# Gated delta net in one block: convolutions copied out of PSUM first, a space of its own for the inversion, the output projection in the working ring, and a new table of places for every step

## What was changed

- Each convolution block is copied by ScalarE from `conv_ps` into a new SBUF buffer `pre` (128 x 518, two of them). The next block's matmuls wait for that copy; the scaling by the last tap and the three taps of VectorE read `pre`. The output of the SiLU is written over `pre`, so the copy waits until the transposes of the block two earlier have read it.
- The inversion gets SBUF of its own (`inv`), apart from the tokens (`wide`) and the normalised keys (`keys`). The squares of keys and queries move into `keys`. `t.Gam` goes away: only its negative is kept.
- The turning of the scan's output (`turned`) and the output projection (`projected`) leave the `ks` banks and become jobs of the ring. The scan's products no longer wait for them. The residuals signal each half.
- Every mark comes from one table `M`; a unit has 12 marks (13 before), the scan begins at mark 16 (13 before), and the merges of a unit's inverse (marks 14.2 to 15.9) lie among the next unit's convolution blocks.

```diff
--- before.py
+++ after.py
@@ -310,7 +310,20 @@
             first[0] = mark
 
 
-P = 13
+P = 12
+LAG = 16
+M = dict(
+    z_mm=-1, stat_mm=0.02, conv_mm=0, tok_mm=1.5, v_mm=1.5, seg_mm=0.8, seg_step=0.3, key0_mm=4.4,
+    key1_mm=4.45, key2_mm=5.1, kk0_mm=5, kk1_mm=5.05, sel_mm=9.9, x1_mm=14.2, y10_mm=14.6, y11_mm=14.65,
+    x20_mm=15.1, x21_mm=15.15, y20_mm=15.6, y21_mm=15.65, turn0_mm=2.4, turn1_mm=2.45, out_mm=2.9,
+    gate_mm=-0.7, state_mm=0, solve_mm=0.5, update_mm=0.9, z_act=-2.5, stat_act=0.05, conv_in=0.15,
+    conv_init=0.3, conv_silu=1.2, tok_out=1.75, v_out=1.75, squares=1.77, seg_exp=1.05, key0_out=4.65,
+    key1_out=4.7, key2_out=5.35, sel_out=10.15, x1_out=14.45, diagonal=15, x20_out=15.35, x21_out=15.4,
+    y20_out=15.85, y21_out=15.9, gate_silu=-0.4, u_out=0.7, o_out=1.2, turn0_out=2.65, turn1_out=2.7,
+    z_vec=-2.8, l_vec=-2.4, stat_vec=0.3, taps=0.5, norms=3.3, normalise=4, kk0_out=5.25, kk1_out=5.3,
+    flip=13.5, y1_out=14.9, residual=0.15, new_state=1.05, variance=1.6, gated=2, projected=3.15, fixtures=-4,
+    seg_in=0.4, decays=1.6, decay_step=0.7, key_pow=3.4, key_ends=4.1, unit=9.9, substitute=10.2, sub_step=0.2,
+    expand=13.7, o_square=1.4, o_norm=1.8, tail=0)
 HU = 6
 SU = HALF * HU
 PADS = 32
@@ -327,32 +340,33 @@
         ("inverse_T", [128, SU, CK]), ("v", [128, HALF, HU, DV])))
     S = p.sb("state", [128, 2, NP, DV])
...
     aa = p.sb("systems", [128, PADS, CK])
+    pre = p.sb("conv_in", [128, 2, 2, PAD + N])
+    sl = pre[:, :, :, :].rearrange("p b s n -> p b (s n)")[:, :, 0:2 * N].rearrange("p b (c s t) -> p b c s t", c=HALF, s=2)
     ac = p.sb("conv_acc", [128, 2, 2, N])
-    sl = p.sb("conv_silu", [128, 2, HALF, 2, CK])
-    wide = p.sb("wide_work", [128, 3072])
+    wide = p.sb("kq_tokens", [128, 2048])
     keys = p.sb("keys_work", [128, 1536])
+    inv = p.sb("inverse_work", [128, 3072])
     seg = p.sb("seg_rhs", [128, HALF, 2, CK])
     ex = p.sb("decay", [128, 3, HALF, 2, CK])
     ss = p.sb("kq_ss", [128, 2, 2, HALF, 2])
     co = p.sb("kq_coef", [128, 2, 3, HALF, 2])
-    xs = p.sb("x_first", [128, SU, 32])
     ot = p.sb("o_tile", [128, 2, HU, DV])
     osq = p.sb("o_sq", [128, HU, DV])
     oT = p.sb("o_T", [128, HU, 128])
     ov = p.sb("o_var", [128, HU])
     gt = p.sb("gate", [128, HU, DV])
-    yt = p.sb("y_tile", [128, HID])
-    zg, zb, za, ze = (p.sb(n, [128, TILES, NH]) for n in ("zg", "zb", "za", "ze"))
+    yt = osq[:, 0, :]
+    zg, zb, za, ze = (ot[:, 0, k, 0:TILES * NH].rearrange("p (c h) -> p c h", c=TILES) for k in range(4))
 
     tk = wide[:, 0:2048].rearrange("p (n w c h d) -> p n w c h d", n=2, w=2, c=HALF, h=2)
-    sq = wide[:, 2048:3072].rearrange("p (x d) -> p x d", d=DK)
-    ttT, tnT = (wide[:, at:at + 512].rearrange("p (i g) -> p i g", i=BASE) for at in (0, 512))
-    tt32, tn32 = (wide[:, at:at + 768].rearrange("p (g i) -> p g i", g=SU) for at in (1024, 1792))
-    a16 = wide[:, 2560:3072].rearrange("p (i b j) -> p i b j", i=BASE, b=2)
+    sq = keys[:, 0:1024].rearrange("p (x d) -> p x d", d=DK)
     kn, qn, qg = (keys[:, at:at + 512].rearrange("p (c h d) -> p c h d", c=HALF, h=2) for at in (0, 512, 1024))
-    t16 = keys[:, 0:512].rearrange("p (i b j) -> p i b j", i=BASE, b=2)
-    tmp = keys[:, 512:640]
-    x2 = keys[:, 640:1408].rearrange("p (g i) -> p g i", g=SU)
+    a16, t16 = (inv[:, at:at + 512].rearrange("p (i b j) -> p i b j", i=BASE, b=2) for at in (0, 512))
+    tmp = inv[:, 1024:1152]
+    ttT, tnT = (inv[:, at:at + 512].rearrange("p (i g) -> p i g", i=BASE) for at in (0, 1024))
+    tt32, tn32 = (inv[:, at:at + 768].rearrange("p (g i) -> p g i", g=SU) for at in (1536, 2304))
+    xs = inv[:, 768:1536].rearrange("p (g i) -> p g i", g=SU)
+    x2 = inv[:, 0:768].rearrange("p (g i) -> p g i", g=SU)
 
     cv = p.ps("conv_ps", [128, 2, 512])
...
+    def when(g):
+        return LAG + P / HALF * g
+
+    def after(g):
+        return when(g) + (M["tail"] if g >= CHUNKS - HALF else 0.0)
+
     ring = []
     for u in range(UNITS4):
         B = P * u
-        ring += [(B + 0.1, "seg", u, 0), (B + 0.2, "seg", u, 1), (B + 0.605, "seg", u, 2)]
-        ring += [(B + b + 0.9, "tok" if b < 6 else "v", u, b) for b in range(12)]
+        ring += [(B + b + M["tok_mm"], "tok", u, b) for b in range(6)]
+        ring += [(B + b + M["v_mm"], "v", u, b) for b in range(6, 12)]
         for n in range(3):
-            ring += [(B + 2 * n + 3.40, "key", u, 3 * n), (B + 2 * n + 3.45, "key", u, 3 * n + 1),
-                     (B + 2 * n + 3.70, "kk", u, 2 * n), (B + 2 * n + 3.75, "kk", u, 2 * n + 1),
-                     (B + 2 * n + 3.97, "key", u, 3 * n + 2)]
-        ring += [(B + 8.30, "sel", u, 0), (B + 11.30, "x1", u, 0), (B + 11.70, "y1", u, 0), (B + 11.75, "y1", u, 1),
-                 (B + 12.30, "x2", u, 0), (B + 12.35, "x2", u, 1), (B + 12.80, "y2", u, 0), (B + 12.85, "y2", u, 1)]
+            ring += [(B + M["seg_mm"] + M["seg_step"] * n, "seg", u, n)]
+            ring += [(B + 2 * n + M[f"key{k}_mm"], "key", u, 3 * n + k) for k in range(3)]
+            ring += [(B + 2 * n + M[f"kk{r}_mm"], "kk", u, 2 * n + r) for r in range(2)]
+        ring += [(B + M["sel_mm"], "sel", u, 0), (B + M["x1_mm"], "x1", u, 0)]
+        ring += [(B + M[f"y1{m}_mm"], "y1", u, m) for m in range(2)]
+        ring += [(B + M[f"x2{m}_mm"], "x2", u, m) for m in range(2)]
+        ring += [(B + M[f"y2{m}_mm"], "y2", u, m) for m in range(2)]
+    for g in range(CHUNKS):
+        ring += [(after(g) + M[f"turn{j}_mm"], "turn", g, j) for j in range(2)]
+        ring += [(after(g) + M["out_mm"], "out", g, 0)]
     ring.sort()
...
+        elif kind == "turn":
+            eng.wait_ge(oT_done, 2 * u + n + 1)
+        elif kind == "out":
+            eng.wait_ge(y_done, u + 1)
...
-                        yield P * u + b - (2.0 if u == 0 and b == 0 else 0.0)
+                        yield P * u + b + M["conv_mm"] - (2.0 if u == 0 and b == 0 else 0.0)
                         k, start = 12 * u + b, at(u)[0] * CK
                         if k:
-                            pe.wait_ge(conv_done, 3 * k)
+                            pe.wait_ge(conv_in, k)
                         w = weight_block(u, b)
                         for s in range(2):
...
                 o = bank("x1", u, 0)
-                pe.wait_ge(blocks_ok, 2 * (u + 1))
+                pe.wait_ge(blocks_ok, 3 * u + 2)
                 emptied(pe, "x1", u, 0)
...
                 u, c = divmod(g, HALF)
                 ph, K = u % 2, kqT[u % 2]
-                if g:
-                    pe.wait_ge(y_done, g - 1) if g >= 2 else None
-                    pe.wait_ge(o_done, 2 * g)
-                    pe.wait_ge(oT_done, 2 * (g - 1))
-                    pe.wait_ge(S_done, su_count(g - 1))
-                if g == CHUNKS - HALF or g == CHUNKS - 2 * HALF or not c:
+                pe.wait_ge(o_done, 2 * g)
+                pe.wait_ge(S_done, su_count(g - 1))
+                if c == 1 or not c:
                     pe.wait_ge(key_done, 9 * (u + 1))
                 for k in range(3):
...
-                if not fresh(g):
-                    pe.wait_ge(r_done, ks_count(g))
                 pe.wait_ge(g_done, 2 * (g + 1))
                 for r in range(2):
+                    if not fresh(g):
+                        pe.wait_ge(r_done, 2 * ks_count(g) - 1 + r)
                     for k in range(3):
...
-            def turned(g):
+            def turned(g, j):
+                o = bank("turn", g, j)
                 pe.wait_ge(on_ready, g + 1)
-                pe.wait_ge(o_done, 2 * min(g + 2, CHUNKS))
-                for j in range(2):
-                    for k in range(3):
-                        m = pe.transpose(ks[j][:, k * 128:(k + 1) * 128], ot[:, g % 2, 3 * j + k, :], t.ident[:, :])
-                    m.then_inc(oT_ps, 1)
+                emptied(pe, "turn", g, j)
+                for k in range(3):
+                    m = pe.transpose(o[:, k * 128:(k + 1) * 128], ot[:, g % 2, 3 * j + k, :], t.ident[:, :])
+                m.then_inc(oT_ps, 1)
 
             def projected(g):
                 ph = (g // HALF) % 2
+                o = bank("out", g, 0)
                 pe.wait_ge(oT_done, 2 * (g + 1))
+                emptied(pe, "out", g, 0)
                 for h in range(HU):
-                    m = pe.matmul(ks[0][:, 0:HID], oT[:, h, :], t.wo[:, HU * ph + h, :], start=h == 0, stop=h == HU - 1)
+                    m = pe.matmul(o[:, 0:HID], oT[:, h, :], t.wo[:, HU * ph + h, :], start=h == 0, stop=h == HU - 1)
                 m.then_inc(y_ps, 1)
 
             def scan():
                 for g in range(CHUNKS):
                     W = when(g)
-                    yield W
+                    yield W + M["gate_mm"]
+                    gate_products(g)
+                    yield W + M["state_mm"]
                     if not fresh(g):
                         state_products(g)
-                    yield W + 0.1
-                    gate_products(g)
-                    yield W + 0.9
```

(173 more changed lines are left out.)

126 lines of the change are left out of this document (58 added, 68 removed).

## The program it belongs to

```python
def _l2norm(x, eps=1e-06):
    return x * jax.lax.rsqrt(jnp.sum(x * x, axis=-1, keepdims=True) + eps)

def _gated_delta_net(hidden_states, Wq, Wk, Wv, Wg, Wo, conv_q, conv_k, conv_v, Wgk, Wb, b_b, A_log, dt_bias, g_norm_weight):
    b, l, _ = hidden_states.shape                      # 8, 512, 128; NH, DK, DV = (12, 64, 128), 4 taps
    q = jax.nn.silu(_causal_depthwise_conv(hidden_states @ Wq, conv_q))
    k = jax.nn.silu(_causal_depthwise_conv(hidden_states @ Wk, conv_k))
    v = jax.nn.silu(_causal_depthwise_conv(hidden_states @ Wv, conv_v))
    gk = -jnp.exp(A_log) * jax.nn.softplus(hidden_states @ Wgk + dt_bias)
    beta = jax.nn.sigmoid(hidden_states @ Wb + b_b)
    ...
    q = _l2norm(q) * SCALE
    k = _l2norm(k)
    ...
    def step(S, inp):
        qt, kt, vt, bt, gt = inp
        S = S * jnp.exp(gt)[..., None, None]
        kv = jnp.einsum('bhk,bhkv->bhv', kt, S)
        delta = (vt - kv) * bt[..., None]
        S = S + jnp.einsum('bhk,bhv->bhkv', kt, delta)
        ot = jnp.einsum('bhk,bhkv->bhv', qt, S)
        return (S, ot)
    _, os_ = jax.lax.scan(step, S0, (qs, ks_, vs, bs, gs))
    o = jnp.moveaxis(os_, 0, 1)
    g = (hidden_states @ Wg).reshape(b, l, NH, DV)
    var = jnp.mean(o * o, axis=-1, keepdims=True)
    o = o * jax.lax.rsqrt(var + 1e-05) * g_norm_weight
    o = o * g * jax.nn.sigmoid(g)
    return o.reshape(b, l, VD) @ Wo
...
mod = (_silu(L0_c) @ L0_wmod).reshape(L0_c.shape[0], 6, 1, -1)
...
h = _layernorm(x, axis=-1) * (1 + ca) + sa
x = x + ga * _L0_attn_ref(h, ...)                      # the gated delta net above
h = _layernorm(x, axis=-1) * (1 + cb) + sb
x = x + gb * _L0_ffn_ref(h, ...)                       # softmax attention, then shared + top-2 of 8 experts
return x
```

## Baseline

| | |
|---|---|
| time, median of 3 runs | 3676.16 us (3675.26 to 3684.86) |
| profiled execution, its own time | 3677.55 us |
| profiled span | 3675.9 us |
| PE busy (TensorE matmul) | 2647.0 us, 72% |
| PEld busy (weight load, overlaps PE) | 1811.2 us, 49% |
| DVE busy (VectorE) | 1824.4 us, 50% |
| ACT busy (ScalarE) | 1485.8 us, 40% |
| POOL busy (GpSimd) | 1034.5 us, 28% |
| granted TensorE clock, mean | 0.811 |

### Its profile

One profiled execution on the slowest core, in us unless ns is written; L12 is line 12 of the kernel. 1 busy time (PEld: TensorE's weight loads), 2 busy tenths in 40 slices (PEclk: granted clock), 3 DMA queues, 4 the chain that ended last, 5 costly groups with the idle time before them and its releaser, 6 DMA issues. The chain is left out here.

```text
span 3675.9 us, 75863 instructions
## 1 busy us (share of the span) xinstructions
PE 2647.0 (72%) x32319; PEld 1811.2 (49%) x32383; DVE 1824.4 (50%) x3721; ACT 1485.8 (40%) x2225; POOL 1034.5 (28%) x1359
## 2 busy tenths in 40 slices
PE   3677776689567777678946777767894677776789
PEld 1555565326345665532634556653362555665235
DVE  3354463744435446464443644547444365454744
ACT  2344443562234443456233444345523344434552
POOL 2344452100134345210013434430002353443000
PEclk9587887899658778789955978788895688777899
DMA  1000000010000000001000000000100000000010
GB/s 48 2 2 2 2 2 2 1 39 1 13 2 2 2 2 2 2 1 39 1 13 1 2 2 2 2 1 1 39 1 13 2 2 2 2 2 1 1 39 6
DMA packets 34671, 27.33 MB, mean 7 GB/s; under 512 B 4990, under 2 KB 33670, under 8 KB 34310
## 3 DMA queue, kind: packets, MB, share of 16 engines
q1 hardware_dynamic: 34310, 22.23, 2.2%
HBM read 20.13 MB, written 2.10 MB: 6 GB/s over the span
## 5 line engine op out<-in xcount | busy, mean ns | idle before, releaser
L949 DVE SCALAR_TENSOR_TENSOR conv_acc<-conv_ps,taps,conv_acc 128x512 f32<-128x512 f32 x576 | 431.8, 750 | 577.1 <-ACT conv_acc L765 563.3
L499 PE MATMUL work_ps<-ident,conv_silu 128*128 128x128 f32 x768 | 167.4, 357 | 226.8 <-ACT conv_silu L775 188.5
L1518 ACT ACTIVATE probs<-sT_ps 128x1024 f32<-128x1024 f32 x256 | 247.5, 1021 | 80.1 <-PE sT_ps L1481 78.4
L482 PE MATMUL conv_ps<-hT,w_kqv 128*128 128x259 f32 x768 | 278.0, 498 | 0.0
L499 PEld LDWEIGHTS work_ps<-ident,conv_silu 128*128 128x128 f32 x768 | 112.4, 180 | 295.2 <-ACT conv_silu L775 241.5
L1129 POOL TENSOR_TENSOR kq_ss<-kq_ss,minus_half 128x16 f32<-128x16 f32 x48 | 139.2, 2900 | 406.5 <-DVE kq_ss L962 406.5
L509 PE MATMUL work_ps<-ident,keys_work 128*128 128x128 f32 x576 | 116.9, 339 | 124.1 <-DVE keys_work L977 109.5
L1289 DVE TENSOR_REDUCE row_max<-max_ps 128x1 f32<-128x512 f32 x256 | 164.5, 685 | 69.3 <-PE max_ps L1284 68.7
L765 ACT ACTIVATE conv_acc<-conv_ps,taps 128x512 f32<-128x512 f32 x192 | 131.9, 687 | 163.1 <-PE conv_ps L482 161.8
L1690 ACT ACTIVATE gate_silu<-gate_ps 128x512 f32<-128x512 f32 x144 | 85.5, 597 | 264.9 <-PE up_ps L1657 263.7
L775 ACT ACTIVATE conv_silu<-conv_acc 128x512 f32<-128x512 f32 x192 | 120.8, 629 | 173.1 <-DVE conv_acc L949 172.6
(11 more groups left out here) (309 smaller groups left out, 6019.5 us busy)
## 6 DMA issues: line engine op xcount, KB each, us to landing
gate_up_w<-in_L_ffn_e_gate SPq DMA_DIRECT2D x4, 1024.0 KB, 5.5
gate_up_w<-in_L_ffn_e_up SPq DMA_DIRECT2D x4, 1024.0 KB, 7.9
down_w<-in_L_ffn_e_down SPq DMA_DIRECT2D x8, 512.0 KB, 9.8
x<-in_L_attn_hidden_states SPq DMA_DIRECT2D x8, 256.0 KB, 4.2
out<-h_ffn SPq DMA_DIRECT2D x16, 128.0 KB, 2.5
w_kqv<-in_L_attn_Wv SPq DMA_DIRECT2D x1, 768.0 KB
wg<-in_L_attn_Wg SPq DMA_DIRECT2D x1, 768.0 KB
wo<-in_L_attn_Wo SPq DMA_DIRECT2D x1, 768.0 KB
```

The lines of the kernel that those rows point to most:

```text
L482: m = pe.matmul(cv[:, s, 0:PAD + N], t.w[:, w * 128:(w + 1) * 128], t.hT[:, s, start:start + PAD + N], start=True, stop=True)
L499: m = pe.transpose(o[:, c * 128:(c + 1) * 128], sl[:, b % 2, c, :, :].rearrange("p s t -> p (s t)"), t.ident[:, :])
L949: ve.scalar_tensor_tensor(out=ac[:, b % 2, :, :], in0=cv[:, :, j:j + N], scalar=t.taps[:, w, j:j + 1], in1=ac[:, b % 2, :, :], op0=ALU.mul ...
L1518: a.activation(pt[:, m % PR, 2 * pair:2 * pair + 2, :], sc[n % RING][:, :, :], ACT.Exp).then_inc(exp_ok, 1)
```

## Expected

The prediction took TensorE, with the order in which its queue waits for other engines, as the bound. Idle time 240 us plus clock 80 less uncovered inverse 60 gave 260 us off 3676, about 3415 us, range 3280 to 3600.

## Timing with the edit

The kernel now needs 3.0% more time.

The changed kernel takes 3782.85 us (median of 4, 3780.51 to 3794.39) against 3675.71 us before (4 runs): a ratio of 1.0295, 95% interval 1.0265 to 1.0325. It is slower by 107 us. The profiled execution took 3781.1 us, its span is 3779.5 us, and the mean granted clock fell from 0.811 to 0.800.

The account below looks back on a forecast made before the run.

Parts of the forecast that it names:

- The change removes the chain in which a scan chunk waits for the projection of the one before.: Scan chunks on TensorE: this wait goes, one of three reasons given for winning 15 us of idle time a unit.
- It frees conv_ps after one copy and not after three taps of 750 ns.: Convolution blocks: conv_ps is free after one ScalarE copy, another reason given for winning 15 us of idle time a unit.
- 132 us on ScalarE, which has room.: ScalarE: 192 added copies of about 0.69 us make 132 us of work, for which it has room.
- The 55.9 us a pass that were put down to the SiLU: TensorE's idle time before the transposes of the convolution blocks, read as waiting for the SiLU, 55.9 us in a pass.
- Half of the idle time, 15 us a unit, goes: TensorE: half of its idle time, 15 us a unit, was to go; 16 units give 240 us.
- a denser TensorE is granted a higher clock, 80 us: TensorE: busier, it should be granted a higher clock, 5 us a unit, 80 us in all.
- the 5% of the clock: TensorE's expected gain from a higher granted clock: 5% of its 102 us of work a unit, 5 us.
- the two windows that the forecast went by: Steady stretch: TensorE busy 93.4 of 120 us in all, at a granted clock of 0.81 and 0.73.
- The unit of 131.6 us in the prediction: One unit's time, 1345.80 less 1214.21; TensorE was taken to work about 102 us of it and idle 29.
- The last unit's inverse is no longer covered: 60 us.: End of each pass: no convolution blocks cover the last unit's inverse, costing perhaps 15 us in each of four passes.
- the sum: Whole kernel: 240 + 80 - 60 = 260 us off 3676, or about 3415 us.
- The other side: Convolution blocks: ring's two banks carry twelve more jobs a unit, each block grows by a copy, about 3800 us; slower: 0.09.

## Afterwards

### Why the prediction was wrong

3415 us, 7% faster, was forecast; 3782.85 us, 2.9% slower, was measured. The main cause has two parts of about the same size, and each was shown by undoing it alone: the turning (transposing) and the projection of a scan chunk's output were put in TensorE's queue ahead of the next chunk's products (with them one chunk later the kernel took 3665.65 us), and the convolution's taps read SBUF beside GpSimd (with the copy out of PSUM and the taps from SBUF both taken out it took 3652.14 us). With both undone it took 3565.5 us, 3.1% faster than before the change. The rest of the change does gain; the two parts more than ate it.

**"The change removes the chain in which a scan chunk waits for the projection of the one before."** This step failed, and placing the turning later alone gave back 117 us. The semaphore waits are gone from the code, but the order of an engine's queue is a wait as well. Before, chunk g's turning stood behind chunk g+1's products; the new table puts it at mark 2.4 of its own chunk, and the next chunk's state product at 3. TensorE then waits at the head of its queue for the same chunk's squares, variance, power and scaling. The timeline of the kernel after, in the drain of the second pass (the last four of the 16 scan chunks of a pass, chunks 12 to 15, which come after the last convolution block), shows one whole turn of it:

```profile
1528.43 0.87 ACT L919 ACTIVATE o_tile<-ks 128x384 f32<-128x384 f32 x2 [2.29 <-PE ks L717]
...
1529.38 1.47 POOL L1210 TENSOR_TENSOR o_sq<-o_tile 128x768 f32<-128x768 f32 x1 [17.09 <-ACT o_tile L919]
...
1530.88 0.95 DVE L1080 TENSOR_REDUCE o_var<-o_sq 128x6 f32<-128x768 f32 x1 [0.81 <-POOL o_sq L1210]
...
1532.12 1.96 POOL L1213 TENSOR_TENSOR o_var<-o_var,minus_half 128x6 f32<-128x6 f32 x1 [1.27 <-DVE o_var L1082]
...
1534.16 1.47 POOL L1217 TENSOR_TENSOR o_tile<-o_tile,o_var 128x768 f32<-128x768 f32 x1
1535.68 0.87 PE L727 MATMUL work_ps<-ident,o_tile 128*128 128x128 f32 x6 [4.00 <-POOL o_tile L1217]
...
1537.25 2.93 PE L736 MATMUL work_ps<-wo,o_T 128*128 128x128 f32 x12 [0.69 <-ACT o_T L929]
1540.11 1.56 PE L651 MATMUL ks<-state,kq_T 64*64 64x128 f32 x24
...
1548.83 0.87 ACT L919 ACTIVATE o_tile<-ks 128x384 f32<-128x384 f32 x2 [2.72 <-PE ks L717]
```

From one chunk's output copy to the next are 20.4 us. The same stretch of the kernel before:

```profile
1509.97 0.87 ACT L889 ACTIVATE o_tile<-ks 128x384 f32<-128x384 f32 x2 [2.29 <-PE ks L690]
...
1510.92 1.47 POOL L1180 TENSOR_TENSOR o_sq<-o_tile 128x768 f32<-128x768 f32 x1 [6.19 <-ACT o_tile L889]
1510.99 0.85 PE L700 MATMUL ks<-ident,o_tile 128*128 128x128 f32 x6 [1.05 <-ACT o_tile L889]
...
1512.53 1.60 PE L707 MATMUL ks<-wo,o_T 128*128 128x128 f32 x12 [0.69 <-ACT o_T L902]
...
1515.03 0.89 PE L622 MATMUL ks<-state,kq_T 64*64 64x128 f32 x24 [0.89 <-DVE x L1068]
...
1522.41 0.87 ACT L889 ACTIVATE o_tile<-ks 128x384 f32<-128x384 f32 x2 [2.29 <-PE ks L690]
```

12.4 us: at 1510.99 TensorE turns the previous chunk, long since normalised, while GpSimd squares this one. Three such steps a pass, 8 us each, four passes: 96 us; the drains measured 90 us longer. Moving the last unit's turnings alone gave back 83 us by the medians, moving all 117 us. The wait feeds itself as well: the same 24 state matmuls take 1.56 us in the one timeline and 0.89 in the other, and the same 12 projection matmuls 2.93 and 1.60. What stood ahead of the slow ones is the idle time of 4.00 us. The windows over the two stretches, after and then before, give the granted clock as the third number from the end:

```profile
1528.00:1549.00 21.00, 13.28 (x150) 11.09 (x146) 5.92 (x18) 3.77 (x9) 4.90 (x3) 0.76 0.00 1
...
1510.00:1522.50 12.50, 9.13 (x142) 7.29 (x142) 5.82 (x18) 3.77 (x9) 4.89 (x3) 1.00 0.01 1
```

TensorE is busy 4.15 us longer there and idle 4.35 us longer: about half of the longer step is busy time, at the lower clock.

**"It frees conv_ps after one copy and not after three taps of 750 ns."** (conv_ps is the one PSUM buffer in which a convolution block is made.) True as far as it goes: the first 12 blocks of a pass take 78.3 us with the copy and 85.4 us without it, though chunk 0's output comes no earlier (140.5 and 135.9 us after the first convolution matmul). But the taps did not stay at 750 ns. They now read two operands from SBUF, and beside GpSimd's wider operations on SBUF tensors one of the two engines is slowed, the taps to 932 ns in the mean. The timeline of the kernel after:

```profile
1139.03 4.07 DVE L976 SCALAR_TENSOR_TENSOR conv_acc<-conv_in,taps,conv_acc 128x512 f32<-128x512 f32 x3
...
1139.26 1.85 POOL L1217 TENSOR_TENSOR o_tile<-o_tile,o_var 128x768 f32<-128x768 f32 x1 [1.17 <-DVE o_tile L1086]
1141.07 1.49 POOL L1160 TENSOR_TENSOR keys_work<-kq_tokens,kq_coef 128x512 f32<-128x512 f32 x1
```

Three taps in 4.07 us, where three took 2.32 before and take 2.32 undisturbed; GpSimd's scaling takes 1.85 us for its 1.47. Which of the two is slowed went by who began: the first of the three taps began 0.23 us before the scaling and took 747 ns, while the scaling took 1846; the second began 0.55 us into the scaling and took 1839. The same pair stands 12 times in the trace, each time so; where the two began within 0.02 us of each other, the tap was the slowed one (up to 2033 ns). Of the 576 taps the 150 without GpSimd beside them took 751 ns in the mean, the 44 whose longest overlap was with its o_tile scaling 1593, the 32 with its squares 1468; the excess over 752 ns sums to 104 us. When they read PSUM, 300 of them overlapped GpSimd's work too, and none took over 753 ns. Making the taps read SBUF, with no copy at all, brought 3652 to 3741 us (in an order in which the next block's matmuls wait for the taps, and with constant weights in place of the block). The Trainium skill's page "SBUF — State Buffer", section "Who interferes with whom", says that a VectorE instruction with two SBUF inputs contends with a GpSimd instruction that reads SBUF and not with one that only writes. The trace agrees: 16 taps beside GpSimd's memsets took 752 ns. But 132 taps beside its power of 128 x 16, an instruction of 2983 ns that does read SBUF, took 750 ns as well; a block held for the whole of the other's instruction would have shown there, and the measurement decides.

**"132 us on ScalarE, which has room."** Right: the 192 copies took 115.5 us, and as many copies placed beside the chain cost only about 20 us of time, 0.55 points. TensorE's wait for the SiLU did shrink (188.5 to 48.4 us in all), but the idle time before those transposes went only from 226.8 to 171.8 us. The 55.9 us a pass that were put down to the SiLU were 47.2 for it and the rest for VectorE.

**"Half of the idle time, 15 us a unit, goes", and "a denser TensorE is granted a higher clock, 80 us".** Both missed; together they were to give 20 us in each of 16 units, 320 us. From the first convolution matmul of a pass to the last, four units, the time went from 492.9 to 479.5 us, 3.4 us a unit. With both losses undone it was 447.0, 11.5 us a unit, 184 us in all: even then little more than half. TensorE's idle time over the whole program rose by 87 us, from 1028.9 to 1115.9. The clock fell from 0.811 to 0.800; with both undone it was 0.823. No row stood behind the 5% of the clock, and of the two windows that the forecast went by the busier one had the lower clock (47.01 us at 0.73, 46.42 at 0.81). The unit of 131.6 us in the prediction was read from two merges; from chunk 0 to chunk 12 a unit took 126.3 us.

**"The last unit's inverse is no longer covered: 60 us."** The size was about right, but it was not all. From the last convolution matmul of a pass to chunk 12's output, where that inverse stands, are 37.1 us before and 58.3 after, 85 us more in four passes; with both losses undone it was still 52.0, 15 us a pass and 60 in four. That this is the inverse is argued from the order; no run changes it alone. Behind chunk 12 the drain lost another 90 us (4 x 22.6), which the sum did not have; with the turnings placed later it lost 26 (4 x 6.6).

**The other side.** "Each of 192 blocks grows by one copy while the idle time only changes its place, about 3800 us" came close in figures, which was in part luck. Much of the idle time did change its place; but half of the loss came from the turning, which it does not name, and of the copy's half, by the two prices measured (99 and 20 us), more came through the taps than through the copy's own time.

What stays open: of the 3.9 points that the copy and its taps cost, stretched taps (2.7) and ScalarE's time (0.55) would make 3.2, but both prices were taken in an order in which the next block's matmuls wait for the taps; the rest was not separated. With the old order kept, the copy and the SBUF taps cost 156 us, and how much of that came from each was not measured. And with both losses undone the stretch behind the last convolution matmul is still 98.0 us a pass for 74.6 before, 94 us in four passes: a loss that no run undid.

### What to carry to other kernels

When a job moves to another buffer so that nobody waits for it, look where it stands in the in-order queue: ahead of independent work it is a wait all the same, and the job that depends on a long chain of other engines belongs one round later. When an operand of a VectorE instruction moves from PSUM to SBUF, count how many SBUF operands it then has and what GpSimd does meanwhile; here that alone took the kernel without the copy from 3652 to 3741 us, 2.4%. Price both by undoing each part alone: the change here held a gain of 3% and two losses that hid it.

### What was not expected of the hardware

- A tap of 128 x 512 with accumulator and input in SBUF takes 751 ns alone, as with the input in PSUM (750), but up to 2166 ns beside GpSimd. GpSimd's scaling of 128 x 768 took 1546 ns in the mean, and 1469 with the taps back in PSUM (1508 before the change); its decay product of 128 x 512 took 1222, and 1047 with them back (1046 before).
- GpSimd's power of 128 x 16 (2983 ns) stretched none of the 132 taps beside it, and beside its small substitution products alone (30 to 128 elements, 466 ns in the mean) 105 taps took only 805 ns in the mean.
